# A graph network with a routed FFN: the last group's sends, one behind each of sixteen pairs in place of four blocks of four

### Which function is being tuned?

```python
def _L0_ffn_ref(x, gate_w, gate_b, w1, b1, w2, b2, gamma, beta):
    gate_logits = x @ gate_w + gate_b
    topk_vals, topk_idx = jax.lax.top_k(gate_logits, K)          # K = 2 of E = 16
    topk_w = jax.nn.softmax(topk_vals, axis=-1)
    h = jax.nn.relu(jnp.einsum('bsh,ehf->bsef', x, w1) + b1)
    expert_out = jnp.einsum('bsef,efh->bseh', h, w2) + b2
    sel = jnp.take_along_axis(expert_out, topk_idx[:, :, :, None], axis=2)
    moe = jnp.sum(topk_w[..., None] * sel, axis=2)
    y = x + moe
    mu = jnp.mean(y, axis=-1, keepdims=True)
    var = jnp.var(y, axis=-1, keepdims=True)
    return (y - mu) / jnp.sqrt(var + EPS) * gamma + beta
x = x + _L0_gnn_ref(_layernorm(x), adj, nodemask, ...)
x = x + _L0_ffn_ref(_layernorm(x), gate_w, ..., beta)
```

### What was edited?

The last group's sixteen sends go one at a time behind the results of pairs 14 to 29 (`LAST_SEND`), where they went four at a time behind pairs 11, 13, 15 and 17. Its routing is spread over every second pair: transposes, gate, counts and VectorE's parts of the second batch come up to eight pairs later, "ends" moves from unit 15 to 23, and the late map from 19 to 29. The sixteen additions of `beta` start behind that map and stand two units apart in place of three.

```diff
-        LAST_T, LAST_GATE, LAST_COUNT, LATE_MAP = {8: 0, 12: 1}, {9: 0, 13: 1}, {11: 0, 15: 1}, 19
+        LAST_T, LAST_GATE, LAST_COUNT, LATE_MAP = {8: 0, 16: 1}, {9: 0, 17: 1}, {12: 0, 20: 1}, 29
         LAST_VECTOR = {2: ["stats 0"], 3: ["moments 0"], 4: ["stats 1"], 5: ["moments 1"],
-                       9: ["logits 0"], 10: ["chosen 0"], 11: ["places 0", "slots 0"],
-                       13: ["logits 1"], 14: ["chosen 1"], 15: ["places 1", "slots 1", "ends"],
-                       16: ["map 0"], 17: ["map 1"], 18: ["map 2", "map 3"], 19: ["map"]}
+                       9: ["logits 0"], 11: ["chosen 0"], 13: ["places 0"], 14: ["slots 0"],
+                       17: ["logits 1"], 19: ["chosen 1"], 21: ["places 1"], 22: ["slots 1"], 23: ["ends"],
+                       25: ["map 0"], 26: ["map 1"], 27: ["map 2"], 28: ["map 3"], 29: ["map"]}
         LAST_RSTD = {1: 0, 3: 1}
-        LAST_NORM, LAST_COPY, LAST_WEIGHT = {6: 0, 9: 1}, {8: 0, 12: 1}, {11: 0, 15: 1}
+        LAST_NORM, LAST_COPY, LAST_WEIGHT = {6: 0, 10: 1}, {8: 0, 16: 1}, {13: 0, 21: 1}
         PAD_ROUND = EARLY // (2 * SLOTS) - 1
-        LAST_SEND = {11: (0, 0, 4), 13: (0, 4, 8), 15: (1, 0, 4), 17: (1, 4, 8)}
-        ADD_BETA = range(LATE_MAP + 1, LATE_MAP + 1 + 3 * B, 3)
+        LAST_SEND = {14 + n: (0, n, n + 1) for n in range(C * K)} | {22 + n: (1, n, n + 1) for n in range(C * K)}
+        ADD_BETA = range(LATE_MAP + 1, LATE_MAP + 1 + 2 * B, 2)
```

### Where does the old version spend its time?

How to read it: one execution, slowest core, us unless ns; L and a number is a source line. 1 busy time by engine, 2 the same in 40 slices (tenths; PEclk the granted TensorE clock), 3 DMA queues, 4 the chain that set the end, 5 groups by cost and what they waited for, 6 DMA issues and landing times.

```text
span 846.9 us, 15748 instructions
## 1 busy us (share of the span) xinstructions
PE 791.4 (93%) x4542; PEld 654.9 (77%) x4542; DVE 729.4 (86%) x2311; ACT 520.2 (61%) x1028; POOL 484.3 (57%) x496
## 2 busy tenths in 40 slices
PE   6999999999999999999999999999999899999291
PEld 4777787787887788788788788788988789999130
DVE  5889989999989998998998998988897578887398
ACT  4776776685686686677668577565544344455064
POOL 3565528536634833842753563364777777777464
PEclk9999999999999999999999999999999899999697
DMA  9325101300300210220130000031323443331483
GB/s 314 133 75 175 50 1 39 112 1 27 124 1 17 83 53 7 75 70 1 36 116 1 26 27 0 14 96 55 96 80 90 129 115 101 89 101 57 157 300 139
DMA packets 55810, 67.40 MB, mean 80 GB/s; under 512 B 9259, under 2 KB 36625, under 8 KB 55600
## 3 DMA queue, kind: packets, MB, share of 16 engines
q1 hardware_dynamic: 46160, 48.70, 18.4%
q0 software_dynamic: 8704, 16.93, 5.6%
q10 hardware_dynamic: 864, 0.76, 0.3%
HBM read 44.12 MB, written 23.28 MB: 80 GB/s over the span
## 4 chain that ended last, share of the span: by engine, by line
PE 76%; DVE 9%; POOL 5%; issue 3%; DMA 3%; SPq 2%; ACT 1%; POOLq 0%; ACTq 0%; DVEq 0%
PE bank L586 11%; PE bank L588 10%; PE bank L587 10%; PE bank L601 8%; PE bank L604 8%; PE bank L621 4%; PE bank L809 3%; PE bank L678 2%; PE bank L663 2%; PE bank L679 2%; PE bank L773 2%; POOL result L562 2%; PE bank L642 2%; DVE stat L1308 1%; PE bank L758 1%
## 5 line engine op out<-in xcount | busy, mean ns | idle before, releaser
L465 POOL TENSOR_TENSOR halves<-h,halves 128x512 fp32r<-128x512 f32 x80 | 103.7, 1296 | 193.7 <-ACT halves L836 192.8
L480 POOL DMA_INDIRECT dispatched<-payload,slots x128 | 131.0, 1024 | 34.2 <-issue 33.0
L899 ACT ACTIVATE r_sb<-bank,bias_rz 128x512 f32<-128x512 f32 x80 | 54.8, 686 | 110.3 <-PE bank L588 110.3
L957 ACT ACTIVATE adj_raw<-bank 128x512 f32<-128x512 f32 x72 | 43.0, 597 | 100.3 <-PE bank L760 100.3
L586 PE MATMUL bank<-halves,w_hh_hi 128*128 128x512 f32 x240 | 95.4, 397 | 2.6 <-DVE w_fused_lo L1219 1.3
L836 ACT ACTIVATE halves<-bank 128x256 fp32r<-128x256 f32 (+1 forms) x188 | 93.1, 515 | 7.7 <-PE bank L737 7.0
L588 PE MATMUL bank<-halves,w_hh_hi 128*128 128x512 f32 x240 | 95.0, 396 | 0.0
L587 PE MATMUL bank<-halves,w_hh_lo 128*128 128x512 f32 x240 | 94.8, 395 | 0.0
L458 POOL TENSOR_TENSOR norm<-norm,exponent 128x4 f32<-128x4 f32 x48 | 63.1, 1314 | 47.7 <-DVE norm L1006 24.5
L601 PE MATMUL bank<-edges_all,halves 128*128 128x512 f32 x320 | 90.0, 403 | 0.0
L915 ACT ACTIVATE n_sb<-t_sb,cols 128x256 f32<-128x256 f32 x160 | 72.6, 501 | 24.1 <-DVE t_sb L1196 23.6
(11 more groups left out here) (215 smaller groups left out, 2278.1 us busy)
## 6 DMA issues: line engine op xcount, KB each, us to landing
adj_raw<-in_adj SPq DMA_DIRECT2D x16, 1024.0 KB, 5.2
adj_raw<-dispatched SPq DMA_DIRECT2D x120, 65.0 KB, 1.9
payload<-in_L_ffn_w SPq DMA_DIRECT2D x8, 512.0 KB, 4.0
edges_all<-result SPq DMA_DIRECT2D x16, 256.0 KB, 3.5
x<-in_x SPq DMA_DIRECT2D x1, 3072.0 KB, 13.1
dispatched<-payload,slots POOLq DMA_INDIRECT x128, 2.4
adj_raw<-result SPq DMA_DIRECT2D x8, 256.0 KB, 5.0
payload<-result SPq DMA_DIRECT2D x8, 256.0 KB, 5.1
```

What stands on the lines that cost most here:

```text
L465: pool.tensor_tensor(h_lo[s], h[s][:, :], h_hi[s].bitcast(FP32), ALU.subtract).then_inc(h_lo_ready, 1)
L480: pool.indirect_dma_start(out=dispatched[:, :], out_offset=bass.IndirectOffsetOnAxis(ap=slots[s][:, n:n + 1], axis=0), in_=payload[s][:, n ...
```

### How long did it take before?

| | us |
|---|---|
| median of three runs | 851.68 (850.59 to 851.8) |
| profiled execution, its own time | 848.69 |
| span of the profile | 846.9 |
| busy: PE / DVE / ACT / POOL | 791.4 / 729.4 / 520.2 / 484.3 |

### Did it help?

The kernel now needs 0.76% more time.

The changed kernel takes 856.39 us (856.22 to 858.36, four runs) against 851.13 us before (four runs by now): 1.0076 times as long, 95% interval 1.0063 to 1.0089. The profiled execution took 856.28 us with a span of 854.5 us, 7.6 us above the span before; that pair of profiles lies 2.3 us wider apart than the medians, since the profiled run before was among the quicker ones of its kernel.

What follows compares the result with a forecast made beforehand. GpSimd, issuing every indirect DMA, was taken as the bound; a load 5.4 to 7 us late, less 1.35 of lag, makes 4 to 6, plus possibly 1 to 3 for the clock: 858.5 us, range 854.5 to 864.

Steps and rivals of the forecast that it cites:

- GpSimd binds, so relief of TensorE's stalls brings nothing: Stalls at 646 to 658: GpSimd, never idle, gains nothing from their relief; its last send moves to 681.70 at the earliest.
- The feared idle time in pairs 11 to 13: GpSimd may starve in pairs 11 to 13, where no send backs it up, moving the last send one or two us later.
- The load, 5.4 to 7 us late: Pair 36's rows: last send 681.7, landing 2.4, SyncE 0.5, load 2.0 give 686.6, or 688 with starving.
- TensorE can't win it back: From pair 36 on, TensorE is full at some 2.68 us a pair, so it can't recover the delay.
- The clock, 1 to 3 us: TensorE's wait of some 10 us ahead of pair 36 may lower the clock, adding 1 to 3 us.
- The slack, 1.35 us: GpSimd's remaining lag, read at pair 69, absorbs at most 1.35 us of the delay, leaving 4 to 6.
- The strongest way to no slowdown: After pair 36 GpSimd and its ring of slots set the pace; time stays at 852; within 0.2% given 0.08.

### Why was the prediction right, and where a term was off?

**The main cause.** The last send of the last group moved behind the results of pair 29, and with it the load of pair 36's rows, which waits for every send. In the trace the last send goes at 680.84 (before: 650.95), and the rows land at 686.52 (before: 681.24, when a pad was what they waited for). Between the two profiles lie 7.6 us: 5.3 are the late load, 2.7 the low clock of TensorE behind the long wait that the late load brings, less 0.4 that GpSimd's slack took up. The runs show that the place of the last send makes this loss: with the sends alone moved and the routing as before the kernel took 859.77 us (3.0 us of it because GpSimd ran short of results ahead of the sends), with the routing spread and the sends in four blocks, the last behind pair 24, it took 849.20, and with the last send behind pair 25 and half the sends still single 849.14. The kernel changed in full took 856.39, and the one before 851.13 (850.30 and 850.68 in the runs made beside the experiments).

| last send | rows of pair 36 in | wait of TensorE for them | time |
|---|---|---|---|
| 650.95 (before) | 681.24 | 0.96 us | 851.13 |
| 668.30 (four blocks, spread routing) | 674.37 | 3.9 us | 849.20 |
| 670.94 (last behind pair 25) | 676.63 | 8.0 us | 849.14 |
| 680.84 (changed) | 686.52 | 16.8 us | 856.39 |
| 685.53 (sends alone, packed routing) | 691.31 | 20.6 us | 859.77 |

**GpSimd binds, so relief of TensorE's stalls brings nothing.** Held. The expectation was that GpSimd issues without a pause, so that only the order of its DMAs counts. From pair 12 up to 685.95 GpSimd had no gap in either kernel, and the stalls of TensorE at 646 to 658 that the blocks of sends had caused did vanish (TensorE busy 12.00 of 12 us there, before 8.39), without any gain. The order of the issues fixed the last send: I said 681.70 at the earliest, and it was 680.84. GpSimd was 0.4 us ahead from its first results on (580.03 before, 579.65 after), and most of the rest is DMAs that took longer than usual (two by 0.2 and 0.5 us before, one by 0.3 after). The feared idle time in pairs 11 to 13 did not come in the changed kernel, whose routing leaves VectorE free there; it did come, with 3.0 us, where the sends were moved under the packed routing.

**The load, 5.4 to 7 us late.** The forecast was the last send, its landing, SyncE and the load in a row. The load was 686.52 - 681.24 = 5.28 us late, at the lower end. Before, GpSimd sent the results of pair 32 4.1 us after they were ready (683.98, 688.08); after, it stood idle 3.92 us over its step for the same results. The send's landing took 2.27 us. The Trainium skill, "Perfetto Trace Analysis", section on the SWDGE DMA instruction, says that the profiler's end of such an instruction is the end of the descriptors' generation, not that of the movement. This trace agrees: the bar of the last send is 0.96 us long, and the send landed 2.27 us after its start.

**TensorE can't win it back.** Held. TensorE was expected to be full behind the load, at some 2.68 us a pair. The groups of hidden transposes lie 2.70 us apart on average over 32 units in both kernels (688.98 to 775.47 before, 696.98 to 783.43 after), most of them 2.67 to 2.69. The same unit, two from the last, began at 778.23 before and at 786.21 after, 7.98 us later, which is, within 0.04, 5.28 of the load, 1.86 in the unit behind it and 0.88 in the next (4.19 against 2.33 us and 3.55 against 2.67). That the pace came out right was in part luck. It was worked out from a lag of GpSimd of about 5 us at pair 36, and the lag there was 3.22 us (695.06, 698.28); GpSimd's own step was taken as 2.55 us a pair, and was 2.63 from pair 36 to 69 (698.28 to 785.08), as some of its DMAs took longer. The two errors nearly cancel.

**The clock, 1 to 3 us.** The wait of TensorE ahead of pair 36 was expected to lower the clock. Right in kind, near the upper end in size; the wait itself was put at some 10 us and was 16.8. The granted clock fell to 0.50, which is 1.2 GHz, while TensorE waited from 670 on, and was still low for its first two units: 0.50 over 686 to 690, 0.68 over 690 to 694, then 1.00. Before, the same fall lay at 660 to 664 (0.50), well ahead of pair 36, and was hidden behind GpSimd's backlog. With 74 matmuls of no use in the wait the clock stayed at 1.00, the two units took 2.23 and 2.68 us, and the kernel took 854.44 us. By those units the low clock cost 2.7 us against the kernel before and 2.8 against that run. That run gave 1.95 back by the medians. In its trace 1.3 was left behind the first two units, because its useless matmuls held the rows up until 688.09, and 1.8 at the last ones (784.39 against 786.21). The Trainium skill, "TensorE: Matmul & The Clock Gate", Part 1, says that the throttled state is the default and activity releases it. The rows agree, with 0.50 over 676 to 682, where TensorE did nothing, and 1.00 over 694 to 698, when it had worked since 686.57.

**The slack, 1.35 us.** This is the term that was mis-sized. GpSimd's lag, the time from a pair's results being ready to the issue of their first DMA, was read at pair 69 and taken as the most that could be absorbed, and 1.35 us was taken off in full. TensorE's last units came 7.98 us later and GpSimd's last result 7.60 us later, so 0.38 us was absorbed. Two things were wrong. The lag is smallest at pair 67 and not at pair 69, and a part of it is no slack. Before, the results of pair 67 were ready at 778.84 and sent 1.13 us later:

```profile
778.24 0.60 DVE L1284 SCALAR_TENSOR_TENSOR t_sb<-bank,adj_raw,t_sb 128x128 f32<-128x128 f32 x2
...
779.97 0.97 POOL L562 DMA_INDIRECT result<-t_sb,adj_raw  x1 [0.30 <-issue]
```

After, they were ready at 786.81, and GpSimd, which stood waiting for them, took them 0.77 us later:

```profile
786.21 0.60 DVE L1284 SCALAR_TENSOR_TENSOR t_sb<-bank,adj_raw,t_sb 128x128 f32<-128x128 f32 x2
...
787.58 0.97 POOL L562 DMA_INDIRECT result<-t_sb,adj_raw  x1 [0.44 <-issue]
```

The same 0.77 us stands at every one of pairs 32 to 44 after, where GpSimd also waited, so it is the time of the hand-over. The slack before was 1.13 - 0.77 = 0.36 us, which is what was absorbed. In the last pairs VectorE's results come 1.6 us apart while GpSimd needs 2.55 us for a pair, so a lag builds up there again: it was 3.23 us at the results of pair 71 before (ready 786.95, sent from 790.18) and 2.84 us after (794.94, 797.78). So a lag read there overstates the slack.

**The total.** 858.5 us was forecast with 854.5 to 864, and 856.39 came. That is a rise of 5.3 us by the medians, where 6.8 was forecast (858.5 over the 851.68 known then). The sum by the traces, 5.28 + 1.86 + 0.88 - 0.38 = 7.64 us, is the difference of the two spans (7.6), and not that of the medians. The strongest way to no slowdown, that TensorE would run the tail faster when let, did not happen.

**What stays open.** The kernels with the last send behind pair 24 or 25 came out 0.2% under the kernel before, but in their profiles GpSimd ends at 792.97 and 793.72 against 792.43. No view here shows where that gain lies, nor why the medians lie 2.3 us closer together than the profiles. The granted clock gives a hint. Of the 33 runs of the kernel before that were made beside the experiments, the 19 with a mean clock of 0.978 or more took 849.9 us on average, and the 14 with 0.976 or less took 851.5; the run in the profile has 0.980. The two kernels with the earlier last send took 849.3 us on average even in their 15 runs at 0.976 or less. So a further fall of the clock may lie open in the kernel before, whose slack is 0.36 us, and hidden in the other two, where the smallest lag leaves 4.9 and 3.5 us above the hand-over. This is not shown: no trace holds a run of the kernel before at the lower clock.

### What carries over to other kernels?

When one engine issues every indirect DMA back to back, moving DMAs about in its queue changes no total but changes which of them is last of a kind; ask first what waits for the last one. A gate such as "all sends landed" is free as long as another gate (here the pads, at 677.85) or the backlog of the bound engine covers it, and costs nearly one for one beyond that. Read the backlog where it is smallest, and take the hand-over (0.77 us here) off: with pair 36's rows in at 676.63 it left 3.5 us, at 681.24 (before) 0.36, and at 686.52 nothing. Spreading work evenly to avoid stalls of an engine that isn't the bound may push its last piece, and the gate on it, past that point.

### What did the runs show of the hardware?

- An idle time of only 2.35 us of TensorE, behind a long busy stretch, was followed by the low clock more than a microsecond after work had resumed at 687.47 (0.72 over 688 to 690, 0.50 over 690 to 692). I had expected the clock to hold through so short a gap. In the kernel before, the clock stayed at 1.00 over 676 to 682, where TensorE was busy 4.24 of 6 us and its longest wait was 0.96 us.
- An idle TensorE of 8.0 us with the clock at 0.57 over 12 us cost nothing in the end where GpSimd had a backlog of results; the low clock cost 2.7 us where it had none (0.56 over 682 to 694, with TensorE back at work from 686.57).
- Back-to-back indirect DMAs of 128 rows on GpSimd keep a step of 1.275 us for sends and for results alike, but now and then the bar of one, mostly 0.96 to 0.98 us, is 1.1 to 1.5 us long (711.21: 1.46 us before), without a wait that the profile shows.
